# Two reorderings in an eight-layer kernel: layer 0's second preparation three loop batches later, and layer 3's subtraction and exponential at the head of their loops

**Trace summary.** One profiled execution on the slowest core, in us unless ns is written; L12 is line 12 of the kernel. 1 busy time (PEld: TensorE's weight loads), 2 busy tenths in 40 slices (PEclk: granted clock), 3 DMA queues, 4 the chain that ended last, 5 costly groups with the idle time before them and its releaser, 6 DMA issues. The chain is left out here.

```text
span 599.7 us, 10394 instructions; the slowest of 8 cores (583.2 to 599.7 us)
## 1 busy us (share of the span) xinstructions
PE 412.4 (69%) x3914; PEld 267.0 (45%) x3914; DVE 398.6 (66%) x914; ACT 282.0 (47%) x486; POOL 201.8 (34%) x211
## 2 busy tenths in 40 slices
PE   7898699952347888759014699944358788787733
PEld 3366457621124657548002577833245335353311
DVE  3876349856748978744567768633258859898855
ACT  4444234432317868634012488742426755545521
POOL 3335126310003313100305801000357878656620
PEclk9999669975757988878555699975758979999985
DMA  8408902950000390029993000009595992850000
GB/s 241 127 3 104 127 2 39 124 146 0 0 2 1 81 119 9 2 106 271 213 167 79 1 20 4 2 13 254 77 130 101 119 119 24 99 59 2 1 0 5
DMA packets 13742, 44.84 MB, mean 75 GB/s; under 512 B 2474, under 2 KB 2586, under 8 KB 13468
## 3 DMA queue, kind: packets, MB, share of 16 engines
q1 hardware_dynamic: 13692, 44.18, 41.9%
HBM read 25.10 MB, written 0.06 MB: 42 GB/s over the span
## 5 line engine op out<-in xcount | busy, mean ns | idle before, releaser
L2699 DVE TENSOR_REDUCE top<-ps 125x16 f32<-125x896 f32 x48 | 52.2, 1087 | 20.4 <-PE ps L2616 19.9
L2752 POOL TENSOR_TENSOR folded<-probs 125x448 f32<-125x448 f32 x48 | 54.5, 1135 | 27.6 <-ACT probs L2677 27.6
L2677 ACT ACTIVATE probs<-ps 125x896 f32<-125x896 f32 x48 | 43.8, 913 | 9.3 <-PE ps L2632 9.3
L2616 PE MATMUL ps<-q_blocks,k_rows 128*128 128x112 bf16 x384 | 28.6, 221 | 21.2 <-ACT probs L2677 16.0
L2616 PEld LDWEIGHTS ps<-q_blocks,k_rows 128*128 128x128 bf16 x384 | 21.2, 101 | 41.8 <-ACT probs L2677 31.4
L1757 DVE CUSTOM_DVE_ANT_0 l1a_logits<-ps,l1a_mask 112x1000 f32<-112x1000 f32 (+1 forms) x32 | 28.7, 934 | 8.2 <-PE ps L1566 8.0
L810 POOL TENSOR_TENSOR scores<-scores,inverse 128x448 f32<-128x448 f32 x16 | 15.7, 982 | 47.5 <-DVE inverse L775 47.5
L1757 DVE CUSTOM_DVE_ANT_0 parts_region<-ps,l2a_fside,l2a_row_floor 112x1000 f32<-112x1000 f32 x16 | 20.1, 1258 | 17.2 <-PE ps L1568 14.6
L1668 ACT ACTIVATE l1a_logits<-l1a_logits,xn_T 112x1500 f32<-112x1500 f32 x16 | 24.8, 1549 | 13.9 <-DVE xn_T L1763 13.8
L1330 POOL TENSOR_SCALAR tok_tmp<-scratch 128x500 f32<-128x500 f32 x6 | 3.6, 603 | 81.8 <-ACT scratch L1223 81.8
L2711 DVE TENSOR_REDUCE sums<-folded 125x16 f32<-125x448 f32 x48 | 29.2, 609 | 1.1 <-POOL folded L2752 1.1
(11 more groups left out here) (411 smaller groups left out, 1138.6 us busy)
## 6 DMA issues: line engine op xcount, KB each, us to landing
k_rows<-parts_region SPq DMA_DIRECT2D x48, 187.5 KB, 21.9
k_rows<-k_parts SPq DMA_DIRECT2D x48, 187.5 KB, 9.2
l2a_fside<-in_fside SPq DMA_DIRECT2D x2, 2625.0 KB, 30.4
experts<-in_experts SPq DMA_DIRECT2D x8, 384.0 KB, 6.1
parts_region<-in_ctxT SPq DMA_DIRECT2D x4, 750.0 KB, 14.1
k_rows<-in_pack_l1a SPq DMA_DIRECT2D x2, 752.0 KB, 16.8
ctx<-in_ctxT SPq DMA_DIRECT2D x2, 750.0 KB, 9.2
l1a_mask<-in_mask SPq DMA_DIRECT2D x2, 656.2 KB, 16.7
```

Source lines behind the costliest of these rows:

```text
L2616: ins = pe.matmul(pair_of(m)[:, a, at * TP:(at + 1) * TP], C.kx[:, n % SETS3, t, c * CH:c * CH + 128], qx[:, b, t, :], start=(at == 0), st ...
L2677: act.activation(pr[:, m % RING, :].rearrange("p (a n) -> p a n", a=2), pair_of(m)[0:CH], ACT.Exp).then_inc(exped, 1)
L2699: v.tensor_reduce(top[:, m % FOLD_RING, :].rearrange("p (a h) -> p a h", a=2), pair_of(m)[0:CH].rearrange("p a (h q) -> p a h q", q=S), X, ...
L2752: pool.tensor_tensor(folded[:, m % FOLD_RING, :].rearrange("p (h q) -> p h q", h=HEADS), z[:, :, 0:S // 2], z[:, :, S // 2:S], ALU.add).th ...
```

**Timings so far.**

| what | before |
|---|---|
| median of 3 runs | 608.85 us (602.76 to 609.1) |
| the profiled execution's own time, its span | 601.51 us, 599.7 us |
| spans of the 8 cores | 583.2 to 599.7 us |
| TensorE / VectorE / ScalarE / GpSimd busy | 69% / 66% / 47% / 34% |
| layer 0 loop, first to last subtraction on VectorE (L765) | 53.0 to 120.7 us |
| layer 3 loop, first to last maximum on VectorE (L2699, 48 chunks) | 449.9 to 566.9 us |
| layer 0, the same positions instruction (L1266) for the second batch, at 88.36 us | 0.99 us |
| layer 3, 477 to 600 us, VectorE's other instructions, mean: reciprocal L2717, low halves L2706, sums L2711 | 243, 260, 609 ns |

**Computes.**

```python
# layer 0 attention, causal over the first 56 keys of each head's view of the context
wei = jnp.einsum('bhqd,bhkd->bhqk', Q, K)
wei = jnp.where(causal[None, None], wei, -jnp.inf)
att = jnp.einsum('bhqk,bhkd->bhqd', jax.nn.softmax(wei, axis=-1), V)
...
# layer 3 attention: two sets of 1500 keys, softmax over the 56 queries (axis 1)
K_ = jnp.concatenate([_split_heads(K1p), _split_heads(K2p)], axis=1)
V_ = jnp.concatenate([_split_heads(V1p), _split_heads(V2p)], axis=1)
scores = jnp.einsum('bqd,bkd->bqk', Q_, K_) / np.sqrt(DIM).astype(np.float32)
A = jax.nn.softmax(scores, axis=1)
out = Q_ + jnp.einsum('bqk,bkd->bqd', A, V_)
```

**Patch.** In layer 0 the constant `PREP_REST` goes from 4 to 7, which moves the second preparation's steps on every engine from loop steps 4 to 9 to loop steps 7 to 12, and lets the repeats of the mask product be 1 up to step 12, not 9. The first preparation's positions go from ahead of the first value copy to behind the last K copy of VectorE. In layer 3 TensorE does the subtraction of m - 2 ahead of the scores of m, and ScalarE the exponential of m - 2 ahead of the move of m - 1. No instruction but the mask repeats is added or removed.

```diff
-    PREP_EARLY, PREP_REST = 3, 4
+    PREP_EARLY, PREP_REST = 3, 7
...
             norm_vector_turned(v, k, TILES_ALL, SIDE_BANK)
-            P.vector(v, 0, 2)
             v.wait_ge(rows_zero, 2)
             values_out(0)
...
             values_out(2)
             rows_out(K_FILL, 7)
+            P.vector(v, 0, 2)
             values_out(3)
...
             for m in range(TOTAL + PV_LAG):
+                if SHIFT_LAG <= m < TOTAL + SHIFT_LAG:
+                    subtract(m - SHIFT_LAG)
                 if m < TOTAL:
                     scores(m)
                 if TURN_LAG <= m < TOTAL + TURN_LAG:
                     turn(m - TURN_LAG)
-                if SHIFT_LAG <= m < TOTAL + SHIFT_LAG:
-                    subtract(m - SHIFT_LAG)
...
             for m in range(TOTAL + SHIFT_LAG):
+                if m >= SHIFT_LAG:
+                    exp(m - SHIFT_LAG)
                 if TURN_LAG <= m < TOTAL + TURN_LAG:
                     move_turned(m - TURN_LAG)
-                if m >= SHIFT_LAG:
-                    exp(m - SHIFT_LAG)
```

**Predicted.** Layer 0's loop was taken as bound by the context transfer at batch 4, layer 3 by a round from scores through exponential to the next scores. Gains of 8 + 1 + 5 = 14 us from 608.85 us gave 595 us, range 586 to 604.

**After the run.** Faster: a run takes 3.2% less time than it did.

The changed kernel takes 587.43 us (median of 4 runs, 583.95 to 598.48) against 606.16 us of the kernel before (4 runs, 602.76 to 609.1): ratio 0.968, 95% interval 0.9626 to 0.9734, or some 19 us less. The profiled execution took 589.11 us, its span 587.3 us, on core 2. (Runs with one die at a lower clock, as the one of 598.48 us, are left out of every ratio, though they count in the medians and ranges.)

A forecast was written before the change was run, and what follows sets the result against it.

The forecast's parts named there:

- the later preparation: Layer 0's loop: second preparation three batches later, when the context has landed, ends TensorE's 5.80 us wait; 8 us gained.
- the positions: Layer 0's first preparation: instruction took 5.55 us beside GpSimd, holding TensorE 1.49 us; moved behind the K copies gives 1 us.
- layer 3: Layer 3's chunks: with the subtraction ahead of the scores the exponential runs beside them; 6 to 7 us, counted as 5 us.
- VectorE's own work: Layer 3: binds after the reordering, 2.2 us per chunk against a period of 2.49 us, 2.42 without the transfer.
- The first third gives nothing: Layer 3: first 12 chunks gain nothing, since the second key set's transfer already holds chunk 12 for 3.2 us.
- The forecast's rival: Layer 3: longer chain adds 0.3 us to 48 chunks (14 us); with layer 0's clock loss, about 618 us; chance of slower 0.05.

**Why the prediction was right, and where it was wrong.**

The forecast was 595 us, 14 us less than 608.85 us: 8 us from the later preparation, 1 us from the positions, 5 us from layer 3. Measured were 587.43 us, 19 us under the 606.16 us of the kernel before: inside the range of 586 to 604 us, by 1.4 us. The terms did not all hold: layer 3's was 7 us too small, and the range had just room for it.

**The main cause is layer 3's reordering, and its gain was sized at less than half.** With layer 3's two reorderings alone on the kernel before it took 593.25 us, ratio 0.9778, and the 48 chunks fell from 116.5 to 104.6 us, where 5 us were forecast. The mechanism was the forecast one. Before, scores of a chunk, turn, subtraction, exponential and the next scores made one round of 2.22 us in chunks without key preparation. With the subtraction ahead of the scores the exponential runs beside them, and VectorE is busy without a pause (16.00 of 16 us in such chunks). Of the 12 us, 9 came in the last 23 chunks. The term that failed is VectorE's own work. It was put at 2.2 us per chunk by adding mean durations (1.09 + 0.24 + 0.26 + 0.61 us), so 0.2 us were left to gain against a mean period of 2.42 us; it measured 1.74 us, 0.48 us under the 2.22 us of the free chunks. The mean period mixed these with slower chunks beside key preparation, and 2.2 us against 2.22 us would have left nothing. Two errors are in the sum of 2.2 us: durations of neighbouring instructions overlap (starts are 1.00, 0.15, 0.05 and 0.53 us apart), and the mean of 0.26 us for the low halves mixed 0.14 us with rarer ones of up to 0.95 us that stood beside GpSimd's work. The trace of the kernel before held the better number: maxima 2.22 us apart with 0.40 us of idle time, so 1.82 us of work.

**The first third gives nothing: right in size, the reason only partly so.** Chunks 0 to 12 took 32.1 us before and 31.5 us after (medians of the 8 cores). The forecast named the key transfer, and before it did hold chunk 12, for 2.0 to 4.2 us on every core. After the change six cores no longer waited for it, and the others 0.6 and 1.9 us; but the first 11 periods had grown from 27.0 to 28.7 us. On core 4 of the changed kernel chunks 11, 12 and 13 begin at 462.2, 464.7 and 467.3 us, a period of 2.55 us without a pause for a transfer. In that part GpSimd is busy for 34.30 and VectorE for 33.85 of 39 us; GpSimd has 1.13 us of fold per chunk and 2 x 1.13 us more for each key piece. That this load sets the pace was read from the trace and not tested by a run.

**Both reorderings are needed.** ScalarE's alone changes nothing (ratio 1.0013), since its exponential still waits for a subtraction behind the scores. TensorE's alone makes the kernel slower, 616.35 us, ratio 1.0157. There the end of the exponential starts GpSimd's fold (the first halving of the sums) just as VectorE comes to the low halves (what bf16 leaves out of the maxima); these took 1.03 to 1.08 us, not 0.14, and the period became 2.63 us. With the fold held until the low halves were done, same order otherwise, the kernel took 597.96 us at a period of 1.89 us, and one core fell to the same period without that wait once its low halves came ahead of the fold. With both orders the round is no longer the limit, and the fold falls into another phase: it begins 0.05 us behind a maximum and ends as the low halves begin. That this phase is what ScalarE's order brings was read from the trace, not tested. The Trainium skill, page "SBUF — State Buffer", section "SBUF: two separate sides", says that VectorE and GpSimd share a pair of SBUF ports as an exclusive lock held for a whole instruction, also where a VectorE instruction with two SBUF inputs meets a GpSimd one that reads SBUF. By that rule the low halves, which have two such inputs, can't be done before the fold ends, and the trace agrees (555.13 + 1.08 against 555.04 + 1.13 us). The forecast's rival, that the longer chain from exponential to scores costs 0.3 us per chunk, did not come about.

**The later preparation: right in size, half of it from the wait and half from the clock.** 8 us were forecast, from a wait of 5.80 us for the context transfer and a stretch at half speed behind it. Two kernels that differ only in it took 593.25 us with the steps at batch 4 and 585.35 us at batch 7, and the loop fell from 69.3 to 61.7 us. With the steps at batch 4 TensorE waited 1.2 to 5.8 us for the context transfer on the eight cores, 3.2 us in the mean; at batch 7 no core waits. The other share is the clock: behind 71 us TensorE spent 11.6 us at half clock at batch 4 and 1.3 us at batch 7, in the mean. By cores without a wait (3.4 us at half clock with a loop of 61.7 us, 20.5 us with 67.3 us) a microsecond at half clock costs about 0.33 us, an estimate, so these 10.3 us come to some 3.4 us. On one core TensorE was granted 0.65 of its clock from 75 to 95 us behind the wait, and 0.81 without it. But half clock also came without any wait: in the profiled execution of the whole change two cores had 20.5 and 33.8 us of it, and loops of 67.3 and 71.1 us where the other six took 61.8 to 62.7 us. So the clock's share varies by core and execution, its link to the wait was read from the traces and not tested by itself, and that 8 us were met so closely is in part luck. With the steps at batch 5 the loop took 65.1 us and part of the wait was left.

**The positions: too large a term.** They took 5.55 us beside GpSimd and the forecast gave their move 1 us, from an idle time of 1.49 us in TensorE. With them put back the changed kernel took 585.35 us against 587.43 us, intervals 0.9603 to 0.9735 and 0.9626 to 0.9734, too wide for 1 us; its layer 0 loop began at 57.1 us against 56.8 us, so some 0.3 us. The trace of the kernel before could have told: on cores 1, 4 and 7 the same instruction took 0.97 us, and their batch loops began at 53.2, 53.4 and 54.6 us, no earlier than the 52.0 to 53.6 us of the five cores where it took 4.6 to 5.9 us. At a granted clock of 0.81 the wait behind it was 0.33 us on one core.

**A false lead.** The two traces side by side show the layer 0 loop 3.7 us later after the change, with TensorE's clock at 0.81 and not 0.92 to 1.00 in the filling. It looked as if the removed stall had cost TensorE its clock. With the positions back, and with layer 0 wholly as before, the clock was 0.81 too. The execution profiled for the kernel before was the exception, not the change the cause.

**What to carry to other kernels.**

Size an engine's own work per step by the spacing of its starts in a stretch where it never idles, and its short instructions by their usual duration and not by the mean, which mixes in those that another engine held. When a loop runs over several engines, a new order can shift two of them into a collision that the round then keeps: look where VectorE's short instructions fall against GpSimd's long ones before calling an order bad. Before a difference of granted clock between two traces is explained by the change, look at a third kernel whose code in that stretch is that of the first, and compare loops of cores that had the same time at half clock.

**What the runs showed of the hardware.**

- A third level of granted clock, 0.81, held on all cores through most of layer 0 in seven of the eight profiled kernels; in the execution of the kernel before two cores had 1.00 from 13 to 53 us in the same code and the others 0.92 to 0.97, and a value turn took 1.84 us, not 2.11 us. The Trainium skill, page "TensorE: Matmul & The Clock Gate", section "Seeing it yourself", tells of a limiter that holds a whole die at 13/16 (81.2%) under dense products on several of its cores. The value agrees. That it is the whole die does not: in the execution of the kernel before cores 2 and 3 had 0.81 from 15 to 30 us, and cores 0 and 1 of the same die 1.00. Why, no run here shows.
- An instruction of 0.14 us on VectorE took up to 1.18 us beside elementwise ones on GpSimd, and the 12 x 1500 integer one 0.97 to 6.1 us by core, in the same code, beside GpSimd's 5.3 us conversion of a mask.
- TensorE ran 33 us at half clock (granted 0.50, from 57 to 90 us on one core) while it was busy for all of them.
- A wait added on GpSimd, which was not the bottleneck, took 18 us off a kernel of 616 us.
